# Per-head inverse roots by GpSimd's power, and tile outputs evicted by ScalarE with the bias in a matmul

## The diff under test

The inverse root of a batch's head norms is no longer worked out on VectorE: GpSimd raises the mean squares to the power -0.5, at the end of its program for slot b and for batch b+2, behind that slot's scatters and gathers. The squares move with it, to unit 9 of the slot before the one that used to compute them (batch 1: slot 0), and `ms` and `rinv` get two buffers. The tile's eviction moves from VectorE to ScalarE, as a copy with a scale, ahead of the relu of the next tile. The second bias is added in PSUM: it is split into three bf16 parts, in rows 0, 32 and 64 of a block that is otherwise zero, and a matmul with a matrix of ones opens each tile's second product. The packed weights of an expert shrink from 1,280 to 1,152 16-bit columns.

```diff
...
 TINY_MAX = 2.0 ** -40
-RSQRT_MAGIC = 0x5F3759DF
 GAIN_LIMIT = 8.0
...
-NEWTON = 3 * 3
 def steps(**counts):
...
-PREP = steps(SQUARES=1, SUMS=1, MS=1, RMS_GUESS=3, RMS_INV=NEWTON, RG=1, XR=1, ROT=3, KF=1, K_HIGH=1, KP=1, QF=T,
+PREP = steps(SQUARES=1, SUMS=1, MS=1, RG=1, XR=1, ROT=3, KF=1, K_HIGH=1, KP=1, QF=T,
              Q_HIGH=1, QP=1, DEN=2, GATE0=2, GATE1=1)
...
 FIRST_SETUP = 39
-SCALES = steps(PEAKS=2, ONES=1, PEAK=1, DIAG=1, BOUND=1, HIDDEN=1, FLOOR=1, EXPONENT=1, UP=2, DOWN=1)
+SCALES = steps(PEAKS=2, ONES=1, PEAK=1, DIAG=1, BOUND=1, HIDDEN=1, FLOOR=1, EXPONENT=1, UP=2, DOWN=2)
 SMALL = 11 * 16
...
 BIAS2 = 4 * HID
-PACK = BIAS2 + 2 * D
+PACK = BIAS2 + D
...
         b1_sb = sb("b1_sb", [P, NE, HC])
+        b2_rest = sb("b2_rest", [65, NE, D])
+        b2_parts = sb("b2_parts", [65, 3, NE, D], BF16)
+        up2 = sb("up2", [P, 1])
         b1_rows = sb("b1_rows", [NE * HC, P])
...
         iota8 = sb("iota8", [P, NE])
-        rt0 = sb("rt0", [P, T * QKH])
-        rt1 = sb("rt1", [P, T * QKH])
...
         stats = sb("stats", [P, T, 6])
-        mhalf = sb("mhalf", [P, T])
+        mhalf = sb("mhalf", [P, T * QKH])
         mv = sb("mv", [P, 4, T, 2])
...
         sq = sb("sq", [P, T, QKH * HD])
-        ms = sb("ms", [P, T * QKH])
-        rinv = sb("rinv", [P, T * QKH])
+        ms = [sb(f"ms{i}", [P, T * QKH]) for i in range(2)]
+        rinv = [sb(f"rinv{i}", [P, T * QKH]) for i in range(2)]
         rg = sb("rg", [P, T * QKH])
...
         w1_in = sem("w1_in")
+        b2_in = sem("b2_in")
+        b2_zeroed = sem("b2_zeroed")
+        b2_step = sem("b2_step")
         w1_psum = sem("w1_psum")
...
         ln_rstd = sem("ln_rstd")
+        rms_inv = sem("rms_inv")
         xn_step = sem("xn_step")
...
             load_x(1)
+            sp.wait_ge(b2_zeroed, 1)
+            for row in (0, 32, 64):
+                sp.dma_start(b2_rest[row:row + 1], b2.unsqueeze(0)).then_inc(b2_in, 16)
             load_x(2)
...
             sp.dma_start(w2_sb, w2.rearrange("p e c d -> p e (c d)")).then_inc(experts_in, 16)
-            sp.dma_start(wpack[:, :, BIAS2:PACK].bitcast(F32), b2.unsqueeze(0).to_broadcast([P, NE, D])).then_inc(w_split, 16)
             sp.wait_ge(zeros_ready, 1)
...
             zero(1)
-            sp.wait_ge(w_split, 16 + 2)
+            sp.wait_ge(w_split, 2 + 3)
             load_x(4)
...
                     pe.wait_ge(y_evacuated, j)
+                pe.matmul(y_of, ones_b[:], wst[r][:, BIAS2:PACK].bitcast(BF16), start=True, stop=False)
                 for c in range(HC):
                     high, low = (wst[r][:, n * HID + c * P:n * HID + (c + 1) * P] for n in (2, 3))
-                    pe.matmul(y_of, hh[j % 2][:, c, :], high, start=(c == 0), stop=False)
+                    pe.matmul(y_of, hh[j % 2][:, c, :], high, start=False, stop=False)
                     pe.matmul(y_of, hh[j % 2][:, c, :], low, start=False, stop=False)
...
+            def y_evacuate(j):
+                act.wait_ge(y_psum, j + 1)
+                need(act, y_stored[j % YR], 16 * (j // YR))
+                nc.scalar.activation(y_sb[j % YR][:], y_of, ACT.Copy, scale=y_scale[:, 0:1]).then_inc(y_evacuated, 1)
...
+                if b == 1 and u in (9, 10, 11):
+                    row, n = 32 * (u - 9), u - 9
+                    act.wait_ge(scale_step, SCALES["DOWN"])
+                    act.wait_ge(b2_step, 1 + 5)
+                    nc.scalar.activation(wpack[row:row + 1, :, BIAS2:PACK].bitcast(BF16), b2_parts[row:row + 1, n], ACT.Copy,
+                                         scale=up2[row:row + 1, 0:1]).then_inc(w_split, 1)
                 if b != 1 or u not in (6, 7, 8, 9):
...
                         x_copy(X_UNIT[unit])
+                    if unit in OUT_UNIT:
+                        y_evacuate(OUT_UNIT[unit])
                     if unit in IN_UNIT:
...
                 pool.wait_ge(stat_step, at(n, STAT_STEPS, STAT["VAR"]))
-                nc.gpsimd.tensor_tensor(rstd[:, n % 4], vare[:, n % 4], mhalf[:], ALU.pow).then_inc(ln_rstd, 1)
+                nc.gpsimd.tensor_tensor(rstd[:, n % 4], vare[:, n % 4], mhalf[:, 0:T], ALU.pow).then_inc(ln_rstd, 1)
...
+            def head_rms(b):
+                pool.wait_ge(prep_step, at(b, PREP_STEPS, PREP["MS"]))
+                nc.gpsimd.tensor_tensor(rinv[pair(b)][:], ms[pair(b)][:], mhalf[:], ALU.pow).then_inc(rms_inv, 1)
...
             nc.gpsimd.memset(zeros_h[:], 0.0).then_inc(zeros_ready, 1)
+            nc.gpsimd.memset(b2_rest[:], 0.0).then_inc(b2_zeroed, 1)
+            nc.gpsimd.memset(wpack[:, :, BIAS2:PACK], 0.0).then_inc(b2_step, 1)
             pool.wait_ge(setup, FIRST_SETUP)
             layer_rstd(0)
+            head_rms(0)
             for n in ROWS[0]:
                 layer_rstd(n)
+            head_rms(1)
+            pool.wait_ge(b2_in, 3 * 16)
+            for n in range(3):
+                nc.gpsimd.tensor_copy(b2_parts[:, n], b2_rest[:]).then_inc(b2_step, 1)
+                pool.wait_ge(b2_step, 1 + 2 * n + 1)
+                if n < 2:
+                    nc.gpsimd.tensor_tensor(b2_rest[:], b2_rest[:], b2_parts[:, n], ALU.subtract).then_inc(b2_step, 1)
+                    pool.wait_ge(b2_step, 1 + 2 * n + 2)
             waiting = []
...
                     layer_rstd(n)
+                if b + 2 < NB:
+                    head_rms(b + 2)
...
-            def rsqrt(b, y, v, t0, t1, base):
...
-                dve.tensor_single_scalar(t0.bitcast(I32), v.bitcast(I32), 1, ALU.arith_shift_right).then_inc(prep_step, 1)
-                dve.tensor_scalar(t1, v, -0.5, None, ALU.mult).then_inc(prep_step, 1)
-                dve.wait_ge(prep_step, at(b, PREP_STEPS, base + 2))
-                dve.tensor_scalar(y.bitcast(I32), t0.bitcast(I32), -1.0, float(RSQRT_MAGIC), ALU.mult, ALU.add)\
-                   .then_inc(prep_step, 1)
-                for n in range(NEWTON // 3):
-                    dve.wait_ge(prep_step, at(b, PREP_STEPS, base + 3 + 3 * n))
-                    dve.tensor_tensor(t0, y, y, ALU.mult).then_inc(prep_step, 1)
-                    dve.wait_ge(prep_step, at(b, PREP_STEPS, base + 4 + 3 * n))
-                    dve.tensor_tensor(t0, t0, t1, ALU.mult).then_inc(prep_step, 1)
-                    dve.wait_ge(prep_step, at(b, PREP_STEPS, base + 5 + 3 * n))
-                    dve.scalar_tensor_tensor(out=y, in0=t0, scalar=1.5, in1=y, op0=ALU.add, op1=ALU.mult)\
-                       .then_inc(prep_step, 1)
...
                 dve.wait_ge(prep_step, at(b, PREP_STEPS, PREP["SQUARES"]))
-                dve.tensor_reduce(ms[:], sq[:].rearrange("p t (h e) -> p (t h) e", e=HD), AX.X, ALU.add).then_inc(prep_step, 1)
+                dve.tensor_reduce(ms[pair(b)][:], sq[:].rearrange("p t (h e) -> p (t h) e", e=HD), AX.X, ALU.add).then_inc(prep_step, 1)
                 dve.wait_ge(prep_step, at(b, PREP_STEPS, PREP["SUMS"]))
-                dve.tensor_scalar(ms[:], ms[:], 1.0 / HD, RMS_EPS, ALU.mult, ALU.add).then_inc(prep_step, 1)
...
-            def head_rms(b):
-                dve.wait_ge(prep_step, at(b, PREP_STEPS, PREP["MS"]))
-                rsqrt(b, rinv[:], ms[:], rt0[:], rt1[:], PREP["MS"])
+                dve.tensor_scalar(ms[pair(b)][:], ms[pair(b)][:], 1.0 / HD, RMS_EPS, ALU.mult, ALU.add).then_inc(prep_step, 1)
...
             def rotate(b):
-                dve.wait_ge(prep_step, at(b, PREP_STEPS, PREP["RMS_INV"]))
-                dve.tensor_tensor(rg[:], rinv[:], qmul[:].rearrange("p t h -> p (t h)"), ALU.mult).then_inc(prep_step, 1)
+                dve.wait_ge(rms_inv, at(b, 1, 1))
+                dve.tensor_tensor(rg[:], rinv[pair(b)][:], qmul[:].rearrange("p t h -> p (t h)"), ALU.mult).then_inc(prep_step, 1)
...
-            def y_evacuate(j):
-                dve.wait_ge(y_psum, j + 1)
-                need(dve, y_stored[j % YR], 16 * (j // YR))
-                dve.scalar_tensor_tensor(out=y_sb[j % YR][:], in0=y_of, scalar=y_scale[:, 0:1], in1=wst[j % WR][:, BIAS2:PACK].bitcast(F32),
-                                         op0=ALU.mult, op1=ALU.add).then_inc(y_evacuated, 1)
...
             def tiles(unit):
-                if unit in OUT_UNIT:
-                    y_evacuate(OUT_UNIT[unit])
                 if unit in IN_UNIT:
...
                 dve.tensor_tensor(y_scale[:], down[:, 1:2], down[:, 2:3], ALU.mult).then_inc(scale_step, 1)
+                dve.tensor_tensor(up2[:], up[:, 1:2], up[:, 2:3], ALU.mult).then_inc(scale_step, 1)
...
-                if k == (3 if b == 1 else 1):
-                    squares(b)
-                if k == (4 if b == 1 else 2):
-                    head_rms(b)
                 if k == 5:
...
+                    if (b, k) == (0, 3):
+                        squares(1)
+                    if k == 9 and b + 2 < NB:
+                        squares(b + 2)
                     routing(b, k)
...
             squares(0)
-            head_rms(0)
             rotate(0)
```

## What the kernel has to compute

```python
xn = layernorm(x)                       # eps 1e-5
q, k, v = xn @ Wq.T, xn @ Wk.T, xn @ Wv.T   # 16 heads of 8 for q, 4 for k and v
v = v * sigmoid(xn @ Wg.T)
q, k = rms_norm(q), rms_norm(k)         # over the 8 of each head: t * rsqrt(mean(t*t) + eps)
q, k = rotary(q) * q_gain, rotary(k)
# each head in two halves of 4: two causal softmax attentions a1, a2, with both halves of v
y = concat(a1 - lam * a2, a1 + lam * a2) @ Wo.T
# experts: 8, hidden 256, the two best of softmax(xn @ Wg2)
h = relu(xn @ W1[e] + b1[e])
f = h @ W2[e] + b2[e]                   # weighted by the two scores and summed
out = x + y + f
```

## Where the time went without the edit

| | TensorE | VectorE | ScalarE | GpSimd | granted clock |
|---|---|---|---|---|---|
| busy in the span, us | 773.9 (85%) | 684.2 (75%) | 493.5 (54%) | 284.2 (31%) | 0.948 |
| 50 to 150 us (100) | 74.66 | 84.34 | 45.03 | 31.04 | 0.86 |
| 130 to 550 us (420) | 373.33 | 340.19 | 231.11 | 117.01 | 0.98 |
| 550 to 850 us (300) | 280.68 | 216.91 | 190.49 | 94.22 | 0.98 |
| 850 to 915.7 us (65.7) | 41.63 | 32.18 | 27.85 | 41.86 | 0.85 |

### Its profile

The page is one execution under the profiler, slowest core; times in us unless marked ns, Lnnn a source line. Parts: engine busy times, 40 slices in busy tenths (PEclk is TensorE's granted clock), DMA queues, the critical chain, the costliest instruction groups (busy, mean ns, idle before and its releaser), DMA issues.

```text
span 915.7 us, 28290 instructions
## 1 busy us (share of the span) xinstructions
PE 773.9 (85%) x10776; PEld 440.8 (48%) x10776; DVE 684.2 (75%) x2632; ACT 493.5 (54%) x767; POOL 284.2 (31%) x295
## 2 busy tenths in 40 slices
PE   2477588979999979888998888999999999999881
PEld 1134244545555545545555555555555555555440
DVE  4588877878888877877778887677677777766743
ACT  0245255545555545545665554566566666666660
POOL 0000660047000617640121120776453220000575
PEclk9689799999999999999999999899999999999995
DMA  6600217644222424423432333453554443332132
GB/s 185 198 1 2 97 66 237 192 156 148 102 102 89 141 100 150 150 86 132 137 117 102 101 118 107 145 172 114 190 163 140 146 139 129 133 129 71 54 84 62
DMA packets 112623, 111.95 MB, mean 122 GB/s; under 512 B 13265, under 2 KB 87137, under 8 KB 112225
## 3 DMA queue, kind: packets, MB, share of 16 engines
q1 hardware_dynamic: 104290, 93.27, 30.2%
q0 software_dynamic: 8192, 16.79, 6.2%
HBM read 25.85 MB, written 33.04 MB: 64 GB/s over the span
## 4 chain that ended last, share of the span: by engine, by line
DVE 36%; PE 36%; POOL 11%; issue 11%; ACT 2%; DMA 2%; SPq 1%; POOLq 0%; DVEq 0%; ACTq 0%
PE pvbank L612 9%; POOL x_slots L806 7%; PE sbank L548 6%; PE sbank L557 5%; POOL yg L821 4%; PE misc L486 3%; DVE hl L1174 2%; DVE partial L1160 2%; PE misc L525 2%; PE ybank L649 2%; DVE proj L1014 2%; DVE pvs L1133 2%; PE ybank L624 2%; DVE y_sb L1169 2%; DVE rt L926 1%
## 5 line engine op out<-in xcount | busy, mean ns | idle before, releaser
L731 ACT ACTIVATE probs<-sbank 128x1024 f32<-128x1024 f32 x384 | 391.0, 1019 | 83.8 <-PE sbank L557 82.8
L612 PE MATMUL pvbank<-probs,vw 128*32 128x128 f32 x6144 | 253.6, 284 | 2.9 <-ACT probs L731 1.2
L821 POOL DMA_INDIRECT yg<-y_slots,pos_i x128 | 122.3, 956 | 198.8 <-DMA y_slots<-y_sb 113.4
L612 PEld LDWEIGHTS pvbank<-probs,vw 128*32 128x32 f32 x6144 | 147.4, 110 | 63.8 <-issue 28.2
L741 ACT ACTIVATE hh<-hbank 128x256 f16<-128x256 f32 x156 | 59.8, 383 | 205.2 <-PE hbank L637 205.2
L548 PE MATMUL sbank<-idb,negb 64*128 64x256 bf16 (+1 forms) x768 | 154.2, 322 | 5.4 <-issue 5.4
L806 POOL DMA_INDIRECT x_slots<-xhl,pos_i x128 | 127.9, 999 | 98.1 <-DVE pos_i L999 60.7
L557 PE MATMUL sbank<-qT,kpad 32*128 32x512 f16 x768 | 152.0, 393 | 0.0
L793 POOL TENSOR_TENSOR rstd<-vare,mhalf 128x2 f32<-128x2 f32 x32 | 22.4, 702 | 326.5 <-DVE vare L914 326.2
L736 ACT ACTIVATE xgT<-ybank 128x256 f16<-128x256 f16 x156 | 59.8, 383 | 85.5 <-PE ybank L624 81.8
L1169 DVE SCALAR_TENSOR_TENSOR y_sb<-ybank,y_scale,wst 128x128 f32<-128x128 f32 x156 | 54.1, 346 | 48.9 <-PE ybank L651 47.4
(11 more groups left out here) (155 smaller groups left out, 1088.7 us busy)
## 6 DMA issues: line engine op xcount, KB each, us to landing
wst<-wpack SPq DMA_DIRECT2D x156, 320.0 KB
xg<-x_slots SPq DMA_DIRECT2D x156, 64.0 KB
y_slots<-y_sb SPq DMA_DIRECT2D x156, 64.0 KB
x_slots<-zeros_h SPq DMA_DIRECT2D x2, 3264.0 KB, 14.6
out_y<-partial SPq DMA_DIRECT2D x32, 128.0 KB
x_slots<-xhl,pos_i POOLq DMA_INDIRECT x128, 2.3
yg<-y_slots,pos_i POOLq DMA_INDIRECT x128
x_slots<-zeros_h SPq DMA_DIRECT2D x1, 1984.0 KB, 12.1
```

What stands on the lines that cost most here:

```text
L612: last = pe.matmul(strip[:, P:S] if kb else every_other(strip, odd), vw[pair(b)][:, (kb * GF + gf) * 32:(kb * GF + gf + 1) * 32], probs[u ...
L731: nc.scalar.activation(dst[:], src[:], ACT.Exp).then_inc(probs_ready, 1)
L821: pool.indirect_dma_start(yg[n % YG][:, t, k, :], None, y_slots[g], bass.IndirectOffsetOnAxis(ap=pos_i[:, k, c:c + 1], axis=0))\
```

## Forecast, written ahead of the run

From about 130 to 850 us TensorE and VectorE take turns, then GpSimd's gathers set the end. 43 us off the chain, less 11 of other waits and 9 of matmuls, plus 10, gives about 33 less: 885 us, between 866 and 905.

## On the chip

The edit cost 1.3% of the run time.

The kernel with the change takes 932.45 us in the median (929.61 to 933.87, four runs), against 919.14 us before on the same chip: 1.0133 times the time, 95% interval 1.0101 to 1.0166. It is 1.3% slower where 33 us less were forecast.

What follows compares the result with a forecast made beforehand.

Steps and rivals of the forecast that it cites:

- 33 us less: Whole kernel: 43 us off the chain, 11 replaced by other waits, 9 for matmuls, some 10 gained from earlier work.
- a few us: GpSimd's power at 128x40, against 0.70 us at 128x2: issued a slot ahead, so it hides.
- slower case: GpSimd's queue delivers roots late, each slot with scatters stalls 2 us, TensorE has no slack: 930 us; slower given 0.06.
- The end was said to be untouched: After 850 us the 11 batches of gathers on GpSimd set the end; the change touches nothing there.
- the 0.3 us forecast: Tile eviction on ScalarE: about 0.3 us each, mostly hidden where ScalarE already waits for the hidden tile, 205.2 us.
- TensorE's 32.0 us of waiting: TensorE's own wait for the tile eviction, 32.0 us, should nearly vanish.
- 0.06 was forecast for the matmul: One more TensorE matmul per tile at 0.06 us; 156 of them cost 9 us.
- The signs on VectorE and TensorE: VectorE's root operations give some 25 us and evictions 18 us off the chain; TensorE's eviction wait nearly vanishes, matmuls cost 9.
- other waits (11 us): A quarter of the 43 us off the chain, 11 us, is replaced by other waits.
- work arriving earlier (10 us): VectorE's work reaches its other consumers earlier, gaining some 10 us.

## Afterwards

### Why the prediction was wrong

**The main cause.** GpSimd's power of a 128x40 tile takes 6.83 us, 218.5 us for 32 of them, and it stands in GpSimd's program in front of the indirect transfers that scatter tokens into the next expert tiles and gather their outputs. With the power cut to two of the forty columns (0.76 us), and its place, waits and semaphores kept, the kernel took 889.5 us instead of 932.45. Put as an operation whose result nobody uses into the kernel with only the eviction moved, it raised the time from 905.2 to 930.4 us. Counted slot by slot (a slot is one batch), 22 of the 32 slots became 40.4 us faster with the change, and four other stretches became 52.5 us slower: the first four slots (14.4), slot 12 (11.8), slots 19 to 21 (19.1), and the end behind slot 29 (7.2). With the power on two columns, 11.7 of these 52.5 us remain.

**The size of the power was a guess, and the step that failed first.** The prediction allowed "a few us" at 128x40, from 0.70 us at 128x2, said that it hides because it is issued a slot ahead, and put it into the sum at nothing. It took 6.83 us, and most of the 52.5 us of loss came from it. The two sizes give (6.83 - 0.71) / 38 = 0.16 us for each further column, so the 0.71 us are not a fixed price. What 128x40 would cost could not be read from the trace of before, which had only the 128x2 form; the bound for a cost in proportion, 20 times 0.70 us, was 14 us, and "a few us" had no ground.

The Trainium skill ("GPSIMD Engine Reference", section 3.1) gives about 2.6 cycles per element for a two-input operation on this engine, and 4497 ns for an addition of 2,048 columns, by estimate 2.2 ns a column. The trace agrees for the subtraction of the bias parts: 2.18 us for 1,024 columns, 2.1 ns each. It does not hold for the power, whose price the section does not give: 161 ns a column, some 75 times as much.

**The path through GpSimd was taken from the wrong consumer.** The prediction looked at when the roots reach the rotation, and gave its slower case, 930 us, to late roots. That this time lies near the measured one is luck: VectorE waited for a root only four times, 15.2 us in all, 12.5 of them by the end of the first slot. The consumer that suffers is the tile load. Tiles stand at fixed units of the slots, so once a group is routed, GpSimd has until the group's first tile to issue up to 44 scatters, 1.27 us apart. The chain of the kernel after, 610 to 680 us (start us, us, what):

```profile
623.04 0.94 POOL yg L845
624.00 6.80 POOL rinv L817
...
630.99 1.05 POOL x_slots L830
...
644.16 0.97 POOL x_slots L830
...
645.43 2.22 DMA x_slots<-xhl,pos_i
...
648.77 2.42 DMA wst<-wpack
...
651.24 0.40 PE ybank L630 x2
```

Read from below: TensorE's first matmul for the fourth group, which turns the inputs of its first tile, waits for the tile's load, that for the last scatter, that for the scatters before it, and those for a power of 6.80 us. The same chain, without the powers, already stood in the kernel before (its chain, 610 to 650 us):

```profile
635.18 0.97 POOL x_slots L806
...
636.45 2.26 DMA x_slots<-xhl,pos_i
...
639.82 2.50 DMA wst<-wpack
642.36 0.28 PE ybank L624 x2
```

The page of before said so, with 7% of the chain on the scatters, and the prediction did not ask what ends there. From the first scatter of this group to its last, GpSimd took 67.0 us before and 67.0 us with the power on two columns, but 79.2 us with the change, 79.4 with only the roots moved and 79.0 with the idle powers: two powers stand inside the run. Slots that became shorter before it do not help, as the run's length is GpSimd's own; the last scatter came 62.3 us after the end of slot 18, against 43.8 us before. So two powers per group were added to a path without slack: 11.8 us in slot 12 and 19.1 us in slots 19 to 21, where 7.5 of the 19.1 are slot 18's gain handed back.

TensorE's clock adds to the loss. Right behind its two long waits for a tile's load, 16.4 and 7.3 us, the granted clock was 0.50 (1.2 GHz, the lower of its two levels) from 418 to 423 us and from 651.3 to 655 us, and the tile matmuls behind the first wait followed each other at 0.11 us in place of 0.06. What the clock cost in all was not separated.

**The end was said to be untouched, and it is 7 us longer.** The root of the last batch is in GpSimd's program ahead of the last gathers. In the kernel before, GpSimd waited 98.9 us for the last tile to be stored and then began them at once (timeline of before):

```profile
852.04 0.94 POOL L821 DMA_INDIRECT yg<-y_slots,pos_i  x1 [98.95 <-DMA y_slots<-y_sb]
```

Timeline of the kernel after, 853 to 870 us (SPq is the issue of a transfer):

```profile
854.54 0.32 SPq L425 DMA_DIRECT2D y_slots<-y_sb  x1
...
858.23 6.75 POOL L817 TENSOR_TENSOR rinv<-ms,mhalf 128x40 f32<-128x40 f32 x1 [15.89 <-DVE ms L1060]
...
865.15 1.02 POOL L845 DMA_INDIRECT yg<-y_slots,pos_i  x1 [0.17 <-issue]
```

The last tile is stored from 854.54 us on, but the gathers start only at 865.15, when the power is done; before, the first of them started at 852.04 us with the last tile evicted from 849.18. The 98.9 us of waiting were not room for this power: it waits for the squares of its batch until 858.23 us, when the last tile, evicted from 854.15 us on, was by estimate already stored (before, 2.9 us passed from eviction to gather).

**The first slots are 14.4 us longer.** With only the roots moved they are 6.8 us longer, with only the eviction moved 1.0 us. At the start the roots do come late, as the prediction's slower case had it: VectorE stands still for the first two for 6.9 and 5.6 us, where it had worked each out in about 2.4 us. The rest, 6.6 us, comes when both halves meet: batch 1's root is done at 58.7 us, GpSimd goes on to split the second bias, and the rotation runs beside it. Timeline of the kernel after, 51 to 67 us:

```profile
51.94 6.79 POOL L817 TENSOR_TENSOR rinv<-ms,mhalf 128x40 f32<-128x40 f32 x1 [11.23 <-DVE ms L1060]
58.68 1.03 POOL L860 CAST b_parts<-b_rest 65x1024 bf16<-65x1024 f32 x1
58.75 1.01 DVE L1080 TENSOR_TENSOR rg<-rinv,qmul 128x40 f32<-128x40 f32 x1 [5.60 <-POOL rinv L817]
...
59.79 2.12 POOL L863 TENSOR_TENSOR b_rest<-b_rest,b_parts 65x1024 f32<-65x1024 f32 x1
59.80 2.46 DVE L1085 TENSOR_TENSOR xr<-proj,rg 128x320 f32<-128x320 f32 x1
...
63.23 2.24 POOL L863 TENSOR_TENSOR b_rest<-b_rest,b_parts 65x1024 f32<-65x1024 f32 x1
63.42 3.33 DVE L1091 TENSOR_TENSOR rb<-xr,sin_sb 128x160 f32<-128x160 f32 x2
...
66.79 0.22 DVE L1094 TENSOR_TENSOR kf<-ra,rb 128x64 f32<-128x64 f32 x1
```

The kernel with only the roots moved has no bias to split, and its rotation runs freely (its timeline, 58 to 61 us):

```profile
58.45 0.20 DVE L1049 TENSOR_TENSOR rg<-rinv,qmul 128x40 f32<-128x40 f32 x1 [5.60 <-POOL rinv L795]
58.68 0.49 DVE L1054 TENSOR_TENSOR xr<-proj,rg 128x320 f32<-128x320 f32 x1
...
60.20 0.22 DVE L1063 TENSOR_TENSOR kf<-ra,rb 128x64 f32<-128x64 f32 x1
```

From the first use of the root (`rg`) to the start of `kf`, 8.0 us pass with the split beside it and 1.75 without: 6.3 of the 6.6 us. The multiplication that takes 0.49 us elsewhere takes 2.46 us here, from the start of GpSimd's subtraction to just behind its end. The Trainium skill ("SBUF — State Buffer", section "SBUF: two separate sides") says that VectorE and GpSimd share one pair of ports under an exclusive lock, and that a VectorE operation with two inputs from SBUF is blocked for the whole of a GpSimd operation that reads SBUF and started first. The rows beside the bias split agree with that; the power, which also reads SBUF, shows nothing of it: 17 of VectorE's 32 two-input subtractions of 128x254 overlap a power in the kernel after, and they take 0.425 us in the mean, as do the other 15. What holds VectorE up beside the split is therefore not shown, only that the split does.

**What held.** The gain was forecast as 33 us net of the new matmuls. In the 22 faster slots it came as 40.4 us, and with the power cut to two columns the whole kernel gained 29 us. The eviction on ScalarE hid in its wait: 0.368 us each, near the 0.3 us forecast, and TensorE's 32.0 us of waiting for it went; the kernel with only the eviction moved gained 13.5 us. The bias matmul was sized about right: in slots 27 and 28, with six tiles each, the whole change takes 23.4 us, and the kernel with only the roots moved 23.0 us, so by estimate 0.07 us a tile for moving the eviction and adding the matmul together, where 0.06 was forecast for the matmul. The signs on VectorE and TensorE were right; the sum left out the 52.5 us lost on and behind the engine that received the work, GpSimd. Its terms for other waits (11 us) and for work arriving earlier (10 us) had no row behind them, and no run measures them singly.

The two halves do not add up. The eviction alone gained 13.5 us and the roots alone lost 8.2, and together they lost 13.3: in the faster slots the gains overlap (18.4 and 32.7 us alone, 40.4 together), and the 6.6 us of the first slots come only with both.

### What to carry to other kernels

An engine with a low busy share can still carry the chain in some stretches: before work is put into its program, find which of its operations other engines end up waiting for, and ask what stands behind the new operation in program order, not only who reads its result. Here a power in front of a scatter or a gather that others waited for lay on the path by nearly its full length (12.2 us for two of 6.8 us in the fourth group, 7.2 us for one at the end), although GpSimd had been busy for only 31% of the span. And an operation is priced at the size at which it will run, or with a bound in proportion to the size, not by the smallest form that the trace happens to show.

### What was new of the hardware

GpSimd's power costs 0.71 us at two columns and 6.83 us at forty (6.75 us at the least, one of 8.65 us), about 0.16 us per column, while its subtraction in the same run costs 2.1 ns per column. VectorE's twelve steps for the same 128x40 tile took about 2.4 us in the kernel before. VectorE's operations with two inputs ran at their usual speed beside GpSimd's powers, and several times slower beside its subtraction of the bias parts (2.46 us in place of 0.49).
